# Another order of the work inside a step on TensorE and ScalarE, in a convolution block with attention

## The edit

On TensorE `attended(q-8)` moves from the head of the step to behind H and the projection. On ScalarE the two scalings of weights move to the head of the step (a_wts only from step 2 on), H is evacuated ahead of z, and the root stands between the scalings and H. What each piece does and waits for is unchanged.

```diff
@@ scalar engine
             for q in STEPS:
                 u = q // UNIT - 1
-                if q % UNIT == 1 and unit(u):
-                    first_rsqrt(u)
-                if has(q - Z_LAG):
-                    z_out(q - Z_LAG)
-                if has(q + 1):
-                    h_out(q + 1)
-                if q % UNIT == 0 and unit(u - 1):
-                    exponential(u - 1)
-                if has(q + 2):
+                if has(q + 2) and q >= UNIT:
                     scaled_a(q + 2)
                 if has(q - Z_LAG):
                     scaled_v(q - Z_LAG)
+                if q % UNIT == 1 and unit(u):
+                    first_rsqrt(u)
+                if has(q + 1):
+                    h_out(q + 1)
+                if has(q - Z_LAG):
+                    z_out(q - Z_LAG)
+                if q % UNIT == 0 and unit(u - 1):
+                    exponential(u - 1)
+                if has(q + 2) and q < UNIT:
+                    scaled_a(q + 2)
                 if q % UNIT == 0 and unit(u):
                     squares(u)
@@ tensor engine
                 u = q // UNIT - 1
-                if has(q - Z_LAG):
-                    attended(q - Z_LAG)
                 if has(q + 1):
                     wait_for_h(q + 1)
                 if has(q - O_LAG):
@@
                             h_columns(q + 1, b, j)
                         if has(q - O_LAG):
                             outputs(q - O_LAG, b, j)
+                if has(q - Z_LAG):
+                    attended(q - Z_LAG)
                 if q % UNIT == 1 and has(q + 3):
                     group_means(q + 3)
```

## What the kernel has to compute

```python
# x: (1024, 64, 14, 64) float32
def _gn(v, G=32, eps=1e-5):                      # groups of 2 channels of the last axis
    g = v.reshape(B_, H_, W_, G, C_ // G)
    m = jnp.mean(g, axis=(1, 2, 4), keepdims=True)
    s = jnp.var(g, axis=(1, 2, 4), keepdims=True)
    return ((g - m) / jnp.sqrt(s + eps)).reshape(v.shape)

def conv(x, w_c, Wq, bq, Wk, bk, Wv, bv, ln_g, ln_b):
    q, k, v = x @ Wq.T + bq, x @ Wk.T + bk, x @ Wv.T + bv
    energy = jnp.einsum('bcqd,bckd->bcqk', q, k)
    energy1 = jnp.einsum('al,bclv->bcav', w_c, energy)
    energy1 = layer_norm(energy1, last axis, 1e-5) * ln_g + ln_b
    att = softmax(energy1 / 8, axis=-1)
    return jnp.einsum('bcal,bclv->bcav', att, v)

out = x + conv(_gn(x), ...)
```

## The kernel as it stood

| | |
|---|---|
| time, median of 3 runs | 474.84 us (473.7 to 476.75) |
| the profiled execution | 474.05 us, span of its slowest core 472.3 us |
| busy: PE, VectorE, ScalarE, GpSimd | 404.8 (86%), 341.6 (72%), 304.9 (65%), 284.6 us (60%) |
| hbd from ps_h, ScalarE L384, x128 | mean 1092 ns, two per step |
| zt from ps_z, ScalarE L393, x64 | mean 917 ns |
| z, TensorE L639, 32 per step | 1.75 us per step |
| idle of VectorE before res L555 | 41.0 us, 40.9 of it for ps_o L690 |
| chain that ended last | PE 40%, POOL 23%, issue 20%, DVE 8%, ACT 3% |

### One profiled run, no edit

One profiled execution on the slowest core, in us unless ns is written; L12 is line 12 of the kernel. 1 busy time (PEld: TensorE's weight loads), 2 busy tenths in 40 slices (PEclk: granted clock), 3 DMA queues, 4 the chain that ended last, 5 costly groups with the idle time before them and its releaser, 6 DMA issues.

```text
span 472.3 us, 18617 instructions; the slowest of 8 cores (463.0 to 472.3 us)
## 1 busy us (share of the span) xinstructions
PE 404.8 (86%) x7560; PEld 267.3 (57%) x7560; DVE 341.6 (72%) x712; ACT 304.9 (65%) x545; POOL 284.6 (60%) x428
## 2 busy tenths in 40 slices
PE   0698889799898999998997999999889989777785
PEld 0345456566665666666664666666566656454452
DVE  7435767858787888888787878888778876665532
ACT  1347658647677777777776777777777767572321
POOL 7415676637666766666666677666666666556510
PEclk9999979889999999999999999999999999999899
DMA  8980225977988898989889889898999866556684
GB/s 246 325 301 5 47 50 160 272 190 218 291 261 272 268 297 240 305 275 287 255 259 290 261 207 308 258 307 257 289 282 272 258 195 196 163 180 212 172 277 173
DMA packets 34021, 110.73 MB, mean 234 GB/s; under 512 B 5136, under 2 KB 5136, under 8 KB 33936
## 3 DMA queue, kind: packets, MB, share of 16 engines
q1 hardware_dynamic: 33792, 109.07, 76.8%
q10 hardware_dynamic: 144, 0.47, 0.3%
HBM read 63.39 MB, written 29.36 MB: 196 GB/s over the span
## 4 chain that ended last, share of the span: by engine, by line
PE 40%; POOL 23%; issue 20%; DVE 8%; ACT 3%; DMA 1%; POOLq 1%; SPq 1%; DVEq 0%; ACTq 0%
PE ps_h L684 13%; PE ps_z L639 10%; PE ps_e L701 6%; POOL att L325 6%; PE ps_m L668 5%; POOL cg L317 4%; POOL t L349 3%; POOL gscale L302 3%; DVE res L555 3%; PE ps_o L690 3%; DVE cent L522 2%; DVE esum L516 2%; ACT hbd L384 2%; POOL t L311 1%; POOL t L343 1%
## 5 line engine op out<-in xcount | busy, mean ns | idle before, releaser
L384 ACT ACTIVATE hbd<-ps_h,h_bias,gscale 64x896 f32<-64x896 f32 x128 | 139.7, 1092 | 51.1 <-PE ps_h L684 49.4
L684 PE MATMUL ps_h<-xt,a_wts 64*64 64x448 f32 x512 | 118.5, 575 | 21.3 <-ACT a_wts L401 7.6
L639 PE MATMUL ps_z<-att_bd,xs 128*64 128x112 f32 x2048 | 117.4, 267 | 9.4 <-issue 8.6
L690 PE MATMUL ps_o<-zt,v_wts 64*64 64x448 f32 x512 | 114.5, 557 | 9.0 <-DVE res L555 8.0
L639 PEld LDWEIGHTS ps_z<-att_bd,xs 128*64 128x64 f32 x2048 | 102.4, 140 | 22.6 <-issue 15.7
L555 DVE SCALAR_TENSOR_TENSOR res<-ps_o,o_bias,xt 128x896 f32<-128x896 f32 x64 | 73.0, 1140 | 41.0 <-PE ps_o L690 40.9
L701 PE MATMUL ps_e<-hbd,xt 128*28 128x64 f32 x4096 | 74.2, 224 | 9.3 <-issue 8.6
L393 ACT ACTIVATE zt<-ps_z 128x896 f32<-128x896 f32 x64 | 58.7, 917 | 36.3 <-PE ps_z L639 35.1
L468 DVE BATCH_NORM_STATS2 stats<-xt 128x6 f32<-128x448 f32 x128 | 75.4, 598 | 0.0
L684 PEld LDWEIGHTS ps_h<-xt,a_wts 64*64 64x64 f32 x512 | 36.1, 138 | 61.5 <-issue 40.6
L701 PEld LDWEIGHTS ps_e<-hbd,xt 128*28 128x28 f32 x4096 | 62.2, 109 | 13.0 <-issue 11.4
(11 more groups left out here) (59 smaller groups left out, 494.8 us busy)
## 6 DMA issues: line engine op xcount, KB each, us to landing
xs<-in_x_rows SPq DMA_DIRECT2D x64, 512.0 KB, 7.4
xt<-in_x_t SPq DMA_DIRECT2D x64, 448.0 KB, 7.7
out_t<-res SPq DMA_DIRECT2D x64, 448.0 KB, 4.2
att_bd<-att_t SPq DMA_DIRECT2D x128, 128.0 KB, 4.0
const<-in_consts ACTq DMA_DIRECT2D x1, 463.0 KB, 5.7
```

Of the source, the lines that this page charges most:

```text
L384: nc.scalar.activation(hbd[batch(b), q % 2, :, b, 0:ROWS].rearrange("p (y h) w -> p y h w", y=SIDES), ps_h[batch(b), :, 0:HALF].rearrange( ...
L639: z = nc.tensor.matmul(ps_z[other(b), i // (BLOCKS // 2), at:at + 2 * DATA], xs[:, q % XS_SLOTS, b, i], att_bd[:, u % BD_SLOTS, :, q % UNI ...
L684: h = nc.tensor.matmul(ps_h[batch(b), j, 0:HALF], a_wts[batch(b), q % W_SLOTS], columns(q, HALF * j, HALF)[batch(b)], start=True, stop=True)
L690: o = nc.tensor.matmul(ps_o[batch(b), c, 0:HALF], v_wts[other(b), q % W_SLOTS], zt[other(b), q % 2, c], start=True, stop=True)
```

## Timing with the edit

Change in run time: +2.0%.

The changed kernel takes 485.69 us (median, 484.9 to 496.12) against 474.85 us before: ratio 1.0203, 95% interval 1.0154 to 1.0251. That is 10.8 us more. In the run of 496.12 us the four cores of one die had a lower granted clock (0.91 to 0.92), and the ratio leaves it out. The profiled run has spans from 475.6 us to 483.4 us, the slowest on core 3.

What follows compares the result with a forecast made beforehand. No engine was taken as full; a ring of single tiles through GpSimd, VectorE and ScalarE set the pace. 474.84 + 1 (steady part) + 2.5 (end) = 478.3 us; predicted 478 us, range 467 to 489.

Steps and rivals of the forecast that it cites:

- The sign: Whole kernel: slower, 478 us from 474.84 us; chances 0.40 slower by over 1%, 0.37 within 1%, 0.23 faster by over 1%.
- 1 us for the steady part: Steady part: net about 0.04 us more per unit of two steps, over 32 units plus 1 us.
- 2.5 us for the end: Last 50 us: z's 1.75 us and zt's 0.92 us now follow the projection's wait; 1 to 4 us, 2.5 in the sum.
- The ring of the steady part: Softmax chain through GpSimd, VectorE and ScalarE, repeating every 12.42 us: minus 0.48 us and plus 0.52 us per unit.
- The rival in which ScalarE's new wait for gscale vanishes and 14 us are gained: Steady part: earlier VectorE results pull gscale forward, 0.48 us gained in some 30 units, 461 us; faster by over 1%: 0.23.
- The prediction counted nothing for mixing: Mixing, now behind z, ends about 1.75 us later against H, but the squares wait for ex by then: nothing added.

## Review

### Why the prediction was right in its sign, and where it missed

The main cause of the measured 10.8 us is the end of the kernel. From the last group-norm scale on, in the last 14 steps, the span grew from 68.8 to 83.4 us, while all that lies ahead of it got 4.4 us shorter. With the order of before put back in those steps alone the kernel took 473.67 us (ratio 0.9955); with only those steps changed it took 488.6 us (ratio 1.0243).

The sign was right, and the size of the total was in part luck. The forecast of 478.3 us added 1 us for the steady part and 2.5 us for the end. Measured were 4.4 us less ahead of the end and 14.6 us more in it. The two terms missed in opposite directions, so that the total missed by 7.4 us where the end alone missed by 12.1 us. Even with the most that the prediction allowed for the end, 4 us, its sum would have been 479.8 us; the range up to 489 us covers 485.69 us by its width, and no term of the sum leads there.

- The ring of the steady part was read rightly. The prediction took 0.48 us per unit out of it (the two weight scalings between exponential and squares) and put 0.52 us in (scalings, H and z evacuated one after the other between gscale and the exponential), net plus 0.04 us. Measured: from the exponential to the next gscale 7.82 us instead of 8.30, from gscale to the exponential 4.72 us instead of 4.12, an interval of 12.55 us instead of 12.43. The sum missed by 0.08 us between the pieces, which are not quite without gaps.
- The plus 1 us over all 32 units missed. The middle, 26 units, got 3.1 us shorter, not longer. 26 intervals at the regular 12.43 us make 323.2 us of the 331.9 us before; the other 8.7 us are single units that came late. After, 26 x 12.55 = 326.3 us of 328.8 leave 2.5 us. Fewer units came late, and the prediction looked at the regular unit only. This holds beyond the one pair: of the 208 intervals of all cores, 24, 27 and 33 were longer than 12.8 us in the three profiles with the whole changed order in the middle, and 51 to 66 in the four profiles with the old order there; the middles were 328.8 to 330.7 us against 331.9 to 333.6 us. What makes a unit late was not isolated.
- The rival in which ScalarE's new wait for gscale vanishes and 14 us are gained did not come: ScalarE waited 82.8 us for it, in 27 waits, between 60 and 430 us. Nor did this wait cause the loss: with a_wts scaled behind the exponential again and all else as changed, the interval was 12.37 us, yet the kernel took 486.55 us.
- The end was the step that failed. The mechanism was named, z's 1.75 us and zt's 0.92 us now following the wait for the result, but sized at 1 to 4 us, where the end lost 14.6 us. The 2.5 us in the sum are about one passage of z and zt, where a cost comes back in step after step. With the order of before put back from step 65 on the end was 76.3 us. So 7.1 us belong to those steps, where projection, z and zt form a ring of 4.47 us per step instead of two pieces of TensorE in 3.33 us at best (34.5 us instead of 28.7 us from the first to the last of these eight projections), and where the last exponential waits 2.25 us longer than its input, behind zt.
- The prediction counted nothing for mixing, which now ends later, as the squares wait for the exponential by then. That fits the steady part, where the interval barely moved. In the three mixing steps of the end nothing else fills the chain: projection, z, mixing, row sums, centring, squares, sums, result, next projection. In the third of them mixing started 5.55 us ahead of the next projection before and 5.56 us after, so all that z adds in front of it comes out behind. The second and the third of them grew by z's 1.7 us each (7.20 to 8.89 us in the third), and the first by more, as a part of its matmuls ran at the half clock. Three times 1.7 us are 5.1 of the 7.5 us that remained. The other 2.4 us are this clock: with the order of before put back from step 65 on, the first mixing step took 10.8 to 12.1 us on the seven cores that ran a part of it at the half clock (0.95 us instead of 0.54 for a matmul of H or the projection), and 9.3 us on the one core that ran it at the full clock, and the step behind it took 6.6 us on the median core instead of 5.87 us.

The Trainium skill, PSUM — Partial Sum Buffer, section "Engine vs sequencer instructions", says that ScalarE works its queue strictly in order. The trace agrees: in the changed kernel the last exponential had its input at 451.13 us and started at 453.38 us, right behind an evacuation ahead of it in the program that waited for z.

### What to carry to other kernels

An order inside a step can be good for one stage and bad for another. Here, while all engines had work of several steps, moving z back changed the interval by 0.12 us; in the drain, the end where no new steps come in, the same piece stood in a serial chain and was paid again and again. Cut the span at marks that every core has, read the drain as a stage of its own, multiply its per-step cost by its number of steps, and give it its own order if need be: with the changed order in the steady part and the old one in the last 14 steps the kernel took 473.67 us, 0.45% under the kernel before (ratio 0.9923 to 0.9986).

### What was not expected of the hardware

The granted clock of TensorE falls in the drain, and unevenly between cores of one run. In the kernel after, after an idle wait of 3.79 us ahead of the projection at 443.03 us, the next 32 matmuls of z took 3.10 us instead of 1.75. The kernel before has such stretches in its end too: on core 1, behind a wait of 2.00 us ahead of the projection at 442.99 us, z took 2.47 us. With TensorE's half of the change alone in the end, the ends of the cores lay between 85.4 and 93.7 us. Two of them in windows from 400 us on (us, then busy us of PE, PEld, DVE, ACT and POOL with counts, granted clock, DMA share, GB/s), core 0 with an end of 85.5 us and core 7 with one of 92.7 us:

```profile
400.00:500.00 100.00, 56.00 (x784) 33.27 (x784) 35.66 (x48) 28.10 (x52) 28.18 (x40) 0.93 0.44 139
...
400.00:500.00 100.00, 68.06 (x893) 40.88 (x884) 38.02 (x53) 30.22 (x56) 30.81 (x44) 0.85 0.45 142
```

The means of 0.93 and 0.85 are mixtures of the full 2.4 GHz and of the half of it. The Trainium skill, TensorE: Matmul & The Clock Gate, section "What's actually happening", says that 1.2 GHz is the state of an idle engine and 2.4 GHz that of a busy one; the stretch behind the 3.79 us wait agrees. The clock is not the main cause of the loss, of whose 14.6 us in the end it makes some 2.4 us, the estimate from steps 59 to 64 above: a core of the kernel after that had 0.95 in this window, near the 0.96 to 0.98 of the kernel before, still had an end of 81.3 us against 68.8 us.

Also not expected: one core's middle can be 10 us longer than another's in the same program (323.3 and 333.6 us with a_wts scaled behind the exponential), so that a shorter regular interval did not show in the time at all. Why the cores differ stays open.
